# Turned context of layers two and three: its loads move from ScalarE's queue to SyncE's, ahead of the stacks

**Profiler page.** The page is one execution under the profiler, slowest core; times in us unless marked ns, Lnnn a source line. Parts: engine busy times, 40 slices in busy tenths (PEclk is TensorE's granted clock), DMA queues, the critical chain, the costliest instruction groups (busy, mean ns, idle before and its releaser), DMA issues.

```text
span 1220.8 us, 29206 instructions
## 1 busy us (share of the span) xinstructions
PE 971.6 (80%) x10976; PEld 844.5 (69%) x10976; DVE 753.7 (62%) x2901; ACT 612.0 (50%) x1483; POOL 483.1 (40%) x437
## 2 busy tenths in 40 slices
PE   3767777787789978878767767889888989889976
PEld 3656766677778756666656656778777768778765
DVE  7565655555356766767567546665666666557863
ACT  2354445443366766767545335454454554445543
POOL 2363444343345554655443314233232433433320
PEclk8797989899899999999889889999998999999998
DMA  5882443452245055453365266256164244328761
GB/s 146 207 222 53 111 115 92 93 139 55 59 81 104 29 114 106 107 115 84 67 143 123 83 148 135 73 123 143 51 143 101 65 88 105 78 71 191 178 145 44
DMA packets 117546, 132.21 MB, mean 108 GB/s; under 512 B 15760, under 2 KB 103840, under 8 KB 111648
## 3 DMA queue, kind: packets, MB, share of 16 engines
q1 hardware_dynamic: 88000, 99.13, 35.9%
q10 hardware_dynamic: 29408, 31.21, 10.8%
HBM read 91.76 MB, written 38.54 MB: 107 GB/s over the span
## 4 chain that ended last, share of the span: by engine, by line
PE 52%; DVE 15%; ACT 12%; DMA 8%; issue 6%; POOL 4%; SPq 1%; ACTq 1%; DVEq 0%; POOLq 0%
PE ps_s L743 28%; DMA c_lo<-ct 6%; PE ps_d L944 5%; PE ps_b L915 4%; PE ps_b L917 3%; PE ps_a L892 3%; PE ps_s L757 3%; DVE m_neg L1381 3%; PE ps_b L926 3%; ACT parts L1059 2%; PE ps_d L954 2%; ACT t L1075 2%; DVE t L1281 2%; ACT t L1006 2%; ACT L1080 2%
## 5 line engine op out<-in xcount | busy, mean ns | idle before, releaser
L1158 ACT ACTIVATE probs<-ps_b 128x512 f32<-128x512 f32 x384 | 211.7, 596 | 172.3 <-PE ps_b L917 132.9
L1381 DVE TENSOR_REDUCE m_neg<-ps_a 128x4 f32<-128x512 f32 (+1 forms) x256 | 164.0, 682 | 42.8 <-PE ps_a L892 42.8
L915 PE MATMUL ps_b<-stacks 97*128 97x128 bf16 x1024 | 142.7, 229 | 38.1 <-ACT m_rows L1151 38.0
L1517 POOL TENSOR_TENSOR parts<-t,parts 128x512 bf16<-128x512 f32 x72 | 82.7, 1149 | 226.6 <-DVE parts L1291 226.6
L917 PE MATMUL ps_b<-m_rows,select 128*128 128x128 bf16 x1024 | 141.9, 228 | 0.0
L915 PEld LDWEIGHTS ps_b<-stacks 97*128 97x128 bf16 x1024 | 102.3, 102 | 52.3 <-ACT m_rows L1151 48.8
L892 PE MATMUL ps_a<-stacks 97*128 97x128 bf16 (+1 forms) x1280 | 123.3, 235 | 18.7 <-DVE m_neg L1371 13.8
L944 PE MATMUL ps_d<-probs,values 128*32 128x128 f32 x3072 | 130.3, 290 | 0.0
L892 PEld LDWEIGHTS ps_a<-stacks 97*128 97x128 bf16 x1280 | 85.3, 100 | 33.6 <-DVE m_neg L1371 17.6
L917 PEld LDWEIGHTS ps_b<-m_rows,select 128*128 128x128 bf16 x1024 | 105.2, 103 | 0.2
L1281 DVE SCALAR_TENSOR_TENSOR t<-ps_s,cols_L,parts 128x256 f32<-128x256 f32 (+1 forms) x104 | 45.8, 479 | 95.6 <-ACT parts L1059 94.2
(11 more groups left out here) (180 smaller groups left out, 2908.6 us busy)
## 6 DMA issues: line engine op xcount, KB each, us to landing
q_parts<-parts SPq DMA_DIRECT2D x32, 384.0 KB, 3.1
k_parts<-parts SPq DMA_DIRECT2D x32, 384.0 KB, 2.8
stacks<-q_parts SPq DMA_DIRECT2D x32, 384.0 KB
stacks<-k_parts SPq DMA_DIRECT2D x96, 128.0 KB
stacks<-k_parts SPq DMA_DIRECT2D x32, 384.0 KB
stacks<-q_parts SPq DMA_DIRECT2D x32, 256.0 KB
x_in<-x_after ACTq DMA_DIRECT2D x24, 256.0 KB, 8.9
x_tok<-x_after ACTq DMA_DIRECT2D x24, 256.0 KB, 6.2
```

The lines of the kernel that those rows point to most:

```text
L915: nc.tensor.matmul(to, k_stack(i)[0:ROWS, k, (h0 + u) // layer.group, cut], q_stack(i)[0:ROWS, h0 + u, cut], start=True, stop=False)
L1158: nc.scalar.activation(probs[:, (2 * n + f) % 4, :], ps_b[f][:], ACT.Exp, scale=-1.0 if is_masked(n) and f else 1.0).then_inc(*b_out.rise( ...
L1381: nc.vector.tensor_reduce(out=m_neg[:, p, f * (U // 2):(f + 1) * (U // 2)], in_=ps_a[f][:].rearrange("p (h k) -> p h k", h=U // 2), axis=A ...
L1517: nc.gpsimd.tensor_tensor(out=parts[n % 2][0:rows_n, 2, 0:tiles, :], in0=temp(key)[0:rows_n, 0:tiles, :], in1=parts[n % 2][0:rows_n, 1, 0: ...
```

**Old kernel.**

| | before |
|---|---|
| time, median of 3 runs | 1224.67 us (1222.86 to 1225.1) |
| time of the profiled execution | 1222.62 us |
| span of the profile | 1220.8 us |
| TensorE matmul busy | 971.6 us (80%) |
| VectorE busy | 753.7 us (62%) |
| ScalarE busy | 612.0 us (50%) |
| GpSimd busy | 483.1 us (40%) |
| chain that ended last: TensorE | 52% |
| chain that ended last: DMA c_lo<-ct | 6% |

**Reference program.**

```python
x = L0(x, ctx_2048, mask_BxS2_bf1)        # 16 heads of 16, layer norm before, MLP behind
x = L1(x, ctx_2048, mask_Bx1xSxS2_ff0)    # 32 heads of 8 over 8 key heads, float mask, layer norm behind
x = L2(ctx_2048, x, mask_BxS2_ik0)        # 16 heads of 16, keys from the context and from x, MLP behind
x = L3(x, ctx_2048, mask_BxS2_bf1)        # 16 heads of 16, layer norm of the context, gated
# each: softmax(q k^T * scale + mask) v, with projections of q, k, v and of the output
```

**Modification.** The function that loads the turned context leaves ScalarE's program, where it stood in the step TX of its group, and stands in SyncE's program at the head of the iteration two before its group, in front of the stacks of the group before it. Its first wait is now for the last values projection of the preceding group instead of the first of them.

```diff
@@ SyncE
+                def load_ct(i):
+                    if layer_of(i).load_ct:
+                        g = i % GROUPS
+                        sp.wait_ge(s_full.sem, s_full.at(("V", i - 1, layer_of(i - 1).key_tiles - 1)))
+                        sp.wait_ge(ct_stored.sem, ct_stored.at((GROUPS - 1, "lo")))
+                        for n, (x, t) in enumerate((("hi", c_hi), ("lo", c_lo))):
+                            sp.dma_start(f32(flat(t[:])), ct_dram[g, n, :, :]).then_inc(*ct_loaded.rise((i, x)))
...
                 for i in range(ITERS + 1):
                     w, x, a, m = i + 1, i + 2, i - 1, i - 2
+                    if real(x):
+                        load_ct(x)
                     if real(w):
                         stack_queries(w)
@@ ScalarE, step TX
                         evacuate(key, layer, *((W1_COL, B1_COL) if layer.ln_x else ()))
-                        load_ct(i)
                         if real(i + 1):
                             load_x(i + 1)
...
-                def load_ct(i):
-                    if layer_of(i).load_ct:
-                        g = i % GROUPS
-                        act.wait_ge(s_full.sem, s_full.at(("V", i - 1, 0)))
-                        act.wait_ge(ct_stored.sem, ct_stored.at((GROUPS - 1, "lo")))
-                        for n, (x, t) in enumerate((("hi", c_hi), ("lo", c_lo))):
-                            act.dma_start(f32(flat(t[:])), ct_dram[g, n, :, :]).then_inc(*ct_loaded.rise((i, x)))
```

**Outcome.** New time over old: 0.9708, so faster.

The changed kernel takes 1186.27 us (median of 4 runs, 1182.98 to 1187.52), the kernel before 1223.76 us beside it: a ratio of 0.9708, with a 95% interval of 0.9666 to 0.975. It is faster by about 37 us, nearly twice the 20 us that were forecast, and outside the range.

A forecast was written before the change was run, and what follows sets the result against it. The prediction took in-order TensorE, idle until the turned context lands, as what the change acts on: 1224.7 - 22.4 (gaps) - 7 (slower matmuls) + 10 (other waits) = about 1205 us, range 1195 to 1217 us.

The forecast's parts named there:

- TensorE's gaps before the key projections: TensorE idle before key projections until the turned context lands: six gaps, 22.4 us in all, all expected to close.
- the slower matmuls behind a gap: Key projection matmuls after each of six gaps, some twelve at 0.10 us each: 7 us more gained (estimate).
- 10 us "given back": Second layer's units, also limited by VectorE and ScalarE: 10 us of the gain return as other waits (estimate).
- The landing time of 6.8 us: Median time the prediction gave for the context load to land, before the change, with up to 14.4 us.
- The feared other side: Third layer: TensorE waits some 4 us for stacks in each of eight groups, 32 us, about 1237 us; slower: 0.06.
- The rival that fell: Follow-up's rival, load behind stacks: ScalarE freed of issuing (up to 2.5 us) keeps most gain, 1185 to 1197 us; no chance given.

**Why the prediction had the right direction and the right mechanism, but half the size.**

**Main cause.** The kernel is faster because the load of the turned context now goes ahead of the stacks of queries and keys of the next group and no longer lands among them. Before, 512 KB of context and 2.3 MB of stacks (in the third layer) were in flight together, and TensorE, which runs in a fixed order, stood idle in front of the key projection until the context had landed. After, the context goes first: the median landing of its loads fell from 9.8 to 3.7 us, the longest from 14.4 to 8.0 us, and TensorE's idle time for it from 27.7 us to none. Two kernels show that the order is the cause. With the load on SyncE's queue but behind the stacks, the gaps were 48.9 us and the time 1234.45 us, above the kernel before. With the load left on ScalarE at its old place and only the stacks held back until it had landed, it landed in 3.0 us, no matmul waited for it, and the time was 1198.47 us.

**What was right.** The prediction said that TensorE's gaps before the key projections are what the load costs, that they would close, and that the slower matmuls behind a gap would come back too; all three happened. It put the slower matmuls at 7 us; TensorE's busy time in iterations 10 to 17 (an iteration holds the attention of one group; 8 to 15 are the second layer's, 16 to 23 the third's), where all the gaps lay, fell from 246.3 to 239.9 us, by 6.4 us. That agreement is rough: in iterations 6 and 7, which had no gap, two executions of the same instructions differ by 4.8 us of busy TensorE.

**The step that failed: 10 us "given back".** The prediction took it that VectorE and ScalarE also limit the units of the second layer and would return 10 us as other waits. Iterations 10 to 17 became 31.8 us shorter, while gaps and slow matmuls together were 27.7 + 6.4 = 34.1 us; so 2.3 us were given back there. Of the 12.4 us by which the sum of 19.4 us fell short of these 31.8 us, this is the largest part, 7.7 us. The second layer, which was to give back the 10 us, gave nothing back: its iterations 8 to 15 became 19.3 us shorter, with 16.0 us of the gaps in them and 2.0 us less of busy TensorE. Iterations 10 to 13 alone became 7.4 us shorter (140.80 to 133.40 us) with only 3.4 us of gaps.

**A term read too small.** The gaps were taken as 22.4 us, from the row that names the load. A seventh, 5.29 us, was called "issue" by the profile, although the matmul behind it reads c_hi and started 0.1 us after c_lo had landed, the later of the two tiles that it waits for. The corrected sum is 27.7 + 6.4 - 2.3 = 31.8 us, where the forecast had 22.4 + 7 - 10 = 19.4 us. The landing time of 6.8 us was misread as well: that row mixes the 16 loads with 8 stores, and the loads alone took a median of 9.8 us. No term of the sum used it, but it made the load look nearer to the 3 us of an undisturbed one than it was.

**What is left.** The corrected sum would have given about 1193 us, still 7 us above the measured 1186.27 us, and that part stays open. The two traces differ by 37.4 us, and 6.5 us of that lie in iterations 6 and 7, which had no gap for the load. A kernel with the same instructions as the kernel before up to there, which differed only later, took 74.90 us for those iterations against 80.30 us. So as much as 5 us there can be the variation of one profiled execution; it does not follow that the medians differ by it. The interval of the measured ratio (0.9666 to 0.975) corresponds to 31 to 41 us, and 31.8 us lies in it; how much of the median beyond that the change brings was not settled.

**The feared other side.** The prediction feared that TensorE would wait for the late stacks in the third layer, some 4 us in each group. It did not: its only two waits for stacks, 3.7 us before and 4.3 us after, lie in the first and the fourth layer, and iterations 18 to 20, which had no gap before, changed by less than 1.1 us each. The slack is real but not without end. When the stacks were held back behind a late load, the next write of query parts stood behind them and took 11.80 us; ScalarE waited for it 8.56, 6.20 and 10.69 us, and about a third of the gain was lost. A little of this is in the change too: ScalarE's waits for these writes rose from 6.7 to 13.2 us. So it matters that the load goes early, too, and not only first: the stacks behind it go out the sooner.

**The rival that fell.** ScalarE's stream was held up by its own issuing: the transfers of c_lo took up to 2.48 us to issue, and the exponentials were idle 6.9 us for "issue" in three places. Freeing ScalarE is not what paid in the main: the kernel that freed it and put the load behind the stacks was slower than the kernel before. It may be worth some 2 us (estimate): in iterations 10 to 13 TensorE's idle time other than the gaps was 26.1 us before and 25.6 us with the second layer's loads left on ScalarE, and 23.6 to 24.1 us in the three kernels in which issuing held ScalarE up less or not at all. The page "DMA: Bandwidth & Descriptors" of the Trainium skill, section "Issuing engines are not separate DMA queues", says that transfers started by different engines run on the same 16 DMA engines and interleave. The trace agrees: beside the stacks the load took 13.3 us from ScalarE's queue, 12.1 us from SyncE's behind them, and 3.0 us in front of them. The section "Queues, rings and completion order" of the same page adds that a DMA engine takes turns between its queues packet by packet. No run here shows the packets' turns, only the landing times that would follow.

**By layer.** With the third layer's loads alone moved, the kernel took 1195.82 us, about 25 us less than before; the loads of the second layer bring the remaining 10 us or so. That is more than their 3.4 us of gaps in the kernel before. The gaps depend on the timing: with the third layer's loads alone moved they were 7.5 us, and iterations 10 to 13 took 146.0 us, against 133.4 us with all loads moved. In front of the stacks the second layer's loads still took a median of 6.0 us, the third layer's 3.2 us; what slows the former was not looked into.

**What to carry to other kernels.**

When a small load that an in-order engine needs soon is in flight beside a large transfer that is needed late, put it ahead of the large one, in issue order and on the same queue; here a second queue gave it no precedence (13.3 us to land beside the large one, 3.0 us in front of it). Look then at what stands behind the large transfer in that queue, because it may inherit the wait. When summing landing times, check that the row holds the loads alone. When summing idle time, add the gaps that the profile calls "issue" if the instruction behind one reads the tile whose transfer has just landed, and give nothing back that no row asks for.

**What the runs showed of the hardware that was not expected.**

The same 512 KB took between 2.8 and 14.4 us to land, over the loads of all five traces, by what was in flight with it. While, in the kernel before, the load issued at 707.11 us was under way, the DMA engines were fully busy (us, then busy time of PE, weight loads, DVE, ACT and POOL, granted clock, DMA share, GB/s):

```profile
707.00:720.00 13.00, 5.12 (x76) 4.03 (x73) 4.45 (x15) 3.66 (x10) 2.42 (x2) 0.84 1.01 204
720.50:728.00 7.50, 7.39 (x59) 6.38 (x60) 3.15 (x9) 2.48 (x6) 1.16 (x1) 0.63 0.10 31
```

Their share was 1.01 at 204 GB/s. The second line is the 7.5 us behind TensorE's gap of 7.84 us: the granted clock there was 0.63, a mean between its levels of 1.2 and 2.4 GHz, where it was 1.00 from 677 to 690 us in the same step after the change. A gap cost more than its own length.
